# Attention loop reordered: queries first, probability copies behind the weight split, statistics two tiles ahead

**Profile.** How to read it: one execution, slowest core, us unless ns; L and a number is a source line. 1 busy time by engine, 2 the same in 40 slices (tenths; PEclk the granted TensorE clock), 3 DMA queues, 4 the chain that set the end, 5 groups by cost and what they waited for, 6 DMA issues and landing times.

```text
span 406.9 us, 7827 instructions
## 1 busy us (share of the span) xinstructions
PE 390.4 (96%) x2132; PEld 332.1 (82%) x2132; DVE 340.1 (84%) x1036; ACT 113.5 (28%) x263; POOL 111.4 (27%) x165
## 2 busy tenths in 40 slices
PE   4789999999989999999999999999999999999996
PEld 4578989888978888888888888888888888888884
DVE  3898889899786888889897888989789897988875
ACT  3477888888932001000010100001000010100000
POOL 5563646556540220202112020220202112020200
PEclk9899999999999999999999999999999999999999
DMA  7900131232000000000000000000000000000000
GB/s 217 348 1 3 52 103 59 95 95 59 2 1 2 0 15 1 13 0 13 0 13 13 0 13 0 13 0 13 13 0 13 0 13 13 0 13 0 15 0 27
DMA packets 8612, 12.71 MB, mean 31 GB/s; under 512 B 1076, under 2 KB 5016, under 8 KB 8472
## 3 DMA queue, kind: packets, MB, share of 16 engines
q1 hardware_dynamic: 8040, 12.44, 9.2%
q10 hardware_dynamic: 560, 0.13, 0.1%
HBM read 10.47 MB, written 2.10 MB: 31 GB/s over the span
## 4 chain that ended last, share of the span: by engine, by line
PE 89%; DVE 4%; issue 3%; ACT 2%; DMA 1%; POOL 1%; ACTq 0%; DVEq 0%; POOLq 0%
PE banks L934 68%; PE banks L1011 5%; PE banks L1001 3%; PE banks L976 3%; PE banks L986 2%; PE banks L989 2%; PE banks L991 2%; PE banks L1051 1%; DMA bk_sb<-in_bk_dram 1%; PE banks L1059 1%; DVE q_hl L638 1%; PE banks L1041 1%; PE banks L1022 1%; PE banks L967 1%; DVE s_max L644 1%
## 5 line engine op out<-in xcount | busy, mean ns | idle before, releaser
L830 DVE SCALAR_TENSOR_TENSOR s_d<-banks,c_cur,s_d 128x256 f32<-128x256 f32 x165 | 72.6, 478 | 25.3 <-PE banks L934 22.2
L934 PE MATMUL banks<-w_h,xf_h 128*128 128x512 f32 x204 | 81.0, 397 | 0.0
L934 PE MATMUL banks<-w_l,xf_h 128*128 128x512 f32 x204 | 79.7, 391 | 0.0
L934 PE MATMUL banks<-w_h,xf_l 128*128 128x512 f32 x204 | 79.5, 390 | 0.0
L418 POOL TENSOR_TENSOR top_e<-euler,top_d 128x9 f32<-128x9 f32 x16 | 29.0, 1813 | 180.4 <-DVE top_d L780 180.4
L934 PE MATMUL banks<-w_h,h_h 128*128 128x512 f32 x180 | 73.0, 405 | 0.0
L934 PE MATMUL banks<-w_l,h_h 128*128 128x512 f32 x180 | 70.5, 391 | 0.0
L934 PE MATMUL banks<-w_h,h_l 128*128 128x512 f32 x180 | 70.1, 389 | 0.0
L830 DVE SCALAR_TENSOR_TENSOR sum<-banks,c_new,sum 128x256 f32<-128x256 f32 x160 | 66.2, 476 | 2.6 <-PE banks L934 2.5
L571 ACT ACTIVATE h_h<-banks 128x256 fp32r<-128x256 f32 x15 | 5.8, 386 | 156.4 <-PE banks L1059 156.4
L934 PEld LDWEIGHTS banks<-w_l,xf_h 128*128 128x128 f32 x204 | 38.3, 188 | 8.1
(11 more groups left out here) (128 smaller groups left out, 621.5 us busy)
## 6 DMA issues: line engine op xcount, KB each, us to landing
stage<-in_w_t_dram SPq DMA_DIRECT2D x12, 512.0 KB, 3.7
out_dram<-x_all SPq DMA_DIRECT2D x16, 128.0 KB, 1.9
x_all<-in_x_dram SPq DMA_DIRECT2D x1, 1024.0 KB, 7.8
x_all<-in_x_dram SPq DMA_DIRECT2D x1, 768.0 KB, 8.0
mask_all<-in_mask_dram SPq DMA_DIRECT2D x2, 256.0 KB, 5.2
x_all<-in_x_dram SPq DMA_DIRECT2D x2, 128.0 KB, 3.7
wk_sb<-in_wk_t_dram SPq DMA_DIRECT2D x1, 256.0 KB, 3.7
wq_sb<-in_wq_t_dram SPq DMA_DIRECT2D x1, 256.0 KB, 4.6
```

The lines of the kernel that those rows point to most:

```text
L830: dve.scalar_tensor_tensor(out=sums[e % 2][:, :], in0=product, scalar=weights[:, e:e + 1], in1=sums[e % 2][:, :], op0=ALU.mult, op1=ALU.ad ...
L934: ins = pe.matmul(dst, a(c), b(c), start=(i == 0), stop=(i == len(terms) - 1))
```

**Old kernel.**

- median of three runs: 410.0 us
- the profiled execution: time, span: 408.6 us, 406.9 us
- TensorE (PE) busy: 390.4 us, 96%
- VectorE (DVE) busy: 340.1 us, 84%
- ScalarE (ACT) busy: 113.5 us, 28%
- GpSimd (POOL) busy: 111.4 us, 27%
- share of TensorE on the chain that ended last: 89%

**Task.**

```python
# x: (2, 1024, 256), ctx: (2, 64, 256), mask: (2, 1024, 64)
n = layernorm(x)
q, k, v = n @ Wq.T + bq, ctx @ Wk.T + bk, ctx @ Wv.T + bv    # 16 heads of 16
p = softmax(where(mask == 0, -1e9, q @ k.T / sqrt(16)))
x = x + (p @ v) @ Wo.T + bo
n = layernorm(x); a = n @ P_w.T
C1, C2, C3 = (dense(softmax(top3(a @ U.T))) for U in (U1, U2, U3))
h = gelu(sum_e C1[:, e] * (n @ W1[e].T))                     # exact gelu
x = x + sum_e C2[:, e] * (h @ W2[e].T) + C3 @ b2
```

**Modification.** On TensorE a step now begins with the queries of tile t + 2; the transposition of the attended values comes ahead of that of the probabilities, and the transposition of the next normalised tile moves from behind the step to between the transposition of the probabilities and the weighing of the values. ScalarE adds the query bias at the head of the step, then splits a weight chunk, then copies the transposed probabilities. VectorE normalises tile t + 4 in place of t + 3 at the end of the step, and takes the statistics of tile t + 5. The prologue and the steps at either end follow suit.

```diff
--- before.py
+++ after.py
@@ -457,7 +457,7 @@
                     act.wait_ge(q_done, t)
                 nc.scalar.activation(xn_t[:, :, :], ps_x, ACT.Copy).then_inc(xt_copied, 1)
-            def q_high(t):
+            def q_biased(t):
                 act.wait_ge(q_done, t + 1)
                 if later(t, 1):
                     act.wait_ge(q_ready, t)
@@ -465,6 +465,8 @@
                 for c in range(C):
                     nc.scalar.activation(q[:, c, :], ps_q[:, c, :], ACT.Identity,
                                          bias=bq_sb[:, c:c + 1]).then_inc(q_copied, 1)
+            def q_high(t):
                 act.wait_ge(q_copied, C * t + C)
                 if later(t, 1):
                     act.wait_ge(s_done, t)
@@ -513,49 +515,49 @@
                     nc.scalar.activation(kt_hh[half * HALF:(half + 1) * HALF, :, group, :].bitcast(F32R),
                                          kt[group * HALF:(group + 1) * HALF, :, :], ACT.Copy).then_inc(kt_hh_set, 1)
             act.wait_ge(bq_in, 16)
+            q_biased(0)
             q_high(0)
             copy_xt(1)
+            q_biased(1)
             q_high(1)
+            copy_xt(2)
             exp_scores(0)
-            copy_xt(2)
+            q_biased(2)
+            copy_pt(0)
+            q_high(2)
             act.wait_ge(o_in, 16)
             nc.scalar.activation(wo_h[:, :, :], wo_sb[:, :, :], ACT.Copy).then_inc(wo_hi, 1)
+            copy_xt(3)
+            exp_scores(1)
             act.wait_ge(ffn_in, 80)
             act.wait_ge(consts_set, 12)
             for i in range(3):
                 r = slice(i * ROW, i * ROW + EXPERTS)
                 nc.scalar.activation(b2_hhl[r, :], b2_sb[r, :], ACT.Copy).then_inc(b2_hi, 1)
-            copy_pt(0)
-            q_high(2)
-            exp_scores(1)
-            copy_xt(3)
-            def attention(t):
+            def split_weights(g, r):
+                act.wait_ge(w_in[r], g * 16 + 16)
+                nc.scalar.activation(w_h[:, g * RING + r, :, :], stage[:, r, :, :], ACT.Copy).then_inc(w_hi, 1)
+            def attention(t, g=None, r=None):
+                q_biased(t + 2)
+                if r is not None:
+                    split_weights(g, r)
                 copy_pt(t)
                 a_high(t - 1)
                 q_high(t + 2)
+                if not isinstance(t, int) or t < T - 3:
+                    copy_xt(t + 3)
                 exp_scores(t + 1)
-            def split_weights(g, r):
-                act.wait_ge(w_in[r], g * 16 + 16)
-                nc.scalar.activation(w_h[:, g * RING + r, :, :], stage[:, r, :, :], ACT.Copy).then_inc(w_hi, 1)
             attention(1)
-            copy_xt(4)
             with act.Fori(0, CHUNKS // RING - 1) as g:
                 for r in range(RING):
-                    attention(g * RING + (r + 2))
-                    split_weights(g, r)
-                    copy_xt(g * RING + (r + 5))
+                    attention(g * RING + (r + 2), g, r)
             for r in range(RING):
-                attention(T - 2 - RING + r)
-                split_weights(CHUNKS // RING - 1, r)
-                if r < RING - 1:
-                    copy_xt(T + 1 - RING + r)
+                attention(T - 2 - RING + r, CHUNKS // RING - 1, r)
             copy_xf(0)
             copy_pt(T - 2)
             a_high(T - 3)
@@ -726,33 +728,37 @@
             subtract_max(1)
             normalise1(3)
             q_low(2)
+            stats1(4)
             dve.wait_ge(g_done, 1)
             dve.tensor_copy(router_w[:, :, :], ps_g).then_inc(setup_dve, 1)
             divide_by_sum(0)
-            stats1(4)
+            normalise1(4)
+            stats1(5)
             dve.wait_ge(b2_hi, 3)
             r = slice(2 * ROW, 2 * ROW + EXPERTS)
             dve.tensor_tensor(b2_hhl[r, :], b2_sb[r, :], b2_hhl[r, :].bitcast(F32),
                               ALU.subtract).then_inc(setup_dve, 1)
-            def attention(t):
+            def attention(t, ahead=2):
                 max_scores(t + 1)
                 subtract_max(t + 1)
                 a_low(t - 1)
-                normalise1(t + 3)
                 q_low(t + 2)
                 divide_by_sum(t)
                 add_attention(t - 1)
+                if ahead > 0:
+                    normalise1(t + 4)
+                if ahead > 1:
+                    stats1(t + 5)
             attention(1)
-            stats1(5)
             dve.wait_ge(x_in[3], 16)
-            with dve.Fori(2, T - 4) as t:
+            with dve.Fori(2, T - 5) as t:
                 attention(t)
-                stats1(t + 4)
+            attention(T - 5, ahead=1)
             stats2(0)
-            attention(T - 4)
+            attention(T - 4, ahead=0)
             normalise2(0)
             def xf_low(t):
@@ -1100,36 +1106,36 @@
             values_project(1)
             router_weights()
             transpose_x(2)
+            queries(2)
             scores(1, 0)
             pe.wait_ge(setup_dve, V_SET)
             transpose_probs(0)
-            queries(2)
+            transpose_x(3)
             weigh_values(0, 0)
-            transpose_x(3)
-            def attention(t, b, b_next):
+            def attention(t, b, b_next, ahead=True):
+                queries(t + 2)
                 scores(t + 1, b_next)
+                transpose_a(t - 1)
                 transpose_probs(t)
-                transpose_a(t - 1)
-                queries(t + 2)
+                if ahead:
+                    transpose_x(t + 3)
                 weigh_values(t, b)
                 output_project(t - 1)
             attention(1, 0, 0)
-            transpose_x(4)
             pe.wait_ge(kbd_set, 3)
             pe.wait_ge(mask_set, 1)
             pe.wait_ge(setup_dve, SETUP)
             with pe.Fori(2, T - 3) as t:
                 attention(t, t // TPB, (t + 1) // TPB)
-                transpose_x(t + 3)
-            attention(T - 3, BATCH - 1, BATCH - 1)
+            attention(T - 3, BATCH - 1, BATCH - 1, ahead=False)
             transpose_xf(0)
             scores(T - 1, BATCH - 1)
```

**Outcome.** Change in run time: +0.63%.

The changed kernel takes 411.86 us in the median of five runs (411.71 to 412.89), the kernel before beside it 409.94 us (408.70 to 410.05): ratio 1.0063, 95% interval 1.0047 to 1.0079, so it is slower by about 0.6% by the ratio over all the runs; the two medians alone are 0.47% apart. The forecast was 410.6 us, within half a per cent. One thing is needed to read these numbers: executions of the kernel before fall into two groups some 1.5 us apart (of 28 runs, 12 took 408.3 to 409.0 us and 16 took 409.8 to 410.2), and the profiled execution of before, 408.6 us, lies in the lower group. The two profiled spans, 406.9 and 410.0 us, are therefore further apart than the medians.

A forecast was written before the change was run, and what follows sets the result against it. The prediction took TensorE to set the pace of the attention loop. Its terms, -1.4 (head wait) + 2.0 (copy) + 1.0 (prologue) - 0.9 (behind the loop), gave +0.7 us: 410.6 us, range 408.2 to 412.6.

The forecast's parts named there:

- The loss in the prologue: Prologue: tile 3's transposition ahead of weighing the first tile's values waits for its normalised input; TensorE idles, net about +1.0 us.
- The step that failed: Prologue: tile 3's normalised input comes only behind a maximum and a subtraction, at about 26 us, so TensorE idles longer.
- The gain at the head of the step: Loop: the scores' wait for the queries' low part goes, at most 0.13 us in each of 11 steps, -1.4 us.
- the 57.57 us over nine steps: Loop before the change: time from second to last shown head, 6.40 us a step, against 6.27 without a wait.
- The cost of the uncovered copy: Loop: only one short transposition covers the probabilities' copy before weighing; 0.15 to 0.2 us a step, about +2 us.
- The gain behind the loop: Output projection: its 0.99 us wait for the attended values' low part shrinks as VectorE arrives earlier; 0.8 to 0.9 us back.
- The sum: Whole kernel: -1.4 + 2.0 + 1.0 - 0.9, or +0.7 us, predicted 410.6 us.
- The likeliest outcome: Whole kernel: time within half a per cent, chance 0.65; faster 0.15, slower 0.20.

**Why the prediction was right in its range and wrong in the prologue.**

The changed kernel is slower because two losses outweigh two gains. The largest single cost is in the loop: with the queries gone from their place, one short transposition is left to cover the copy of the probabilities, and TensorE loses 0.22 us a step, 2.4 us in eleven, where the queries at the head of the step gain 1.6. With a second transposition put back to cover the copy, and nothing else changed, the kernel took 408.86 us, ratio to before 0.9993 (0.9976 to 1.0009): no loss is left, as the gains then pay for what the prologue still costs. This cost was forecast. The loss that the forecast had wrong is in the prologue, +2.60 us where +1.0 was forecast. The change takes the statistics two tiles ahead of the norm. To fill that lead, VectorE normalises tile 4 and takes the statistics of tile 5 before it may start the maximum of tile 2.

All stretches here are from one profiled execution of each kernel. That of the kernel before took 406.9 us from end to end and that of the changed kernel 410.0; the medians, 409.94 and 411.86 us, are closer.

- **The loss in the prologue, forecast as +1.0 us, was +2.60 us, and its mechanism was wrong.** The forecast had TensorE lose time because transposing normalised tile 3 now stands ahead of weighing tile 0's values. That wait is there, 2.10 us, but the order by itself costs nothing: from the maximum of tile 1 to the end of step t = 1 it was 12.28 us with the old order put back, and 12.28 us with the new order in an execution whose clock stayed up. The kernel before took 11.05. The step that failed looked for what blocks TensorE first and did not add up VectorE's queue: from one maximum to the next it grew from 6.54 to 8.30 us, by 1.76, which is 0.73 of normalising, 0.63 of statistics, 0.27 of waiting for GpSimd and small rests. With the two pieces of work moved behind the maximum, and tile 0's values weighed first, the 12.28 us became 11.16: about 1.1 us are VectorE's. The changed kernel itself took 13.27, because the granted clock fell to the lower level behind TensorE's wait: another 1.0 us, for which the forecast had no term. The remaining 0.5 us, most of it ahead of the maximum of tile 1, was not taken apart.
- **The gain at the head of the step, forecast as 0.13 us in each of eleven steps, was right.** With the copy of the probabilities covered, a step takes 6.30 us where it took 6.44 before: 0.14 us, 1.6 us in eleven. The wait for VectorE's low part, which showed at four heads between 40 and 104 us with 0.8 us in all, is gone; the rest of the 1.6 us was not taken apart. One reading was off without effect: the 57.57 us over nine steps run from the first of the three shown heads, not from the second.
- **The cost of the uncovered copy, forecast as 0.15 to 0.2 us a step, was right in kind and slightly small.** A step with one short transposition between the probabilities and the weighing takes 6.52 us, with two 6.30: 0.22 us, 2.4 us in eleven.
- **The gain behind the loop, forecast as 0.8 to 0.9 us, was 0.40 us.** The wait of 0.99 us for the low part of the attended values went, as forecast. But the first step behind the eleven has no tile left to transpose, so no transposition at all covers the copy, and TensorE stood 0.40 us there; the forecast had counted the copy for eleven steps only.
- **The sum, +0.7 us forecast and +1.9 us measured in the medians,** has the right sign. (Added to 410.0 us it makes 410.7, not the 410.6 us that was stated.) The two terms of the loop were close, the gain behind it came to half, and the prologue missed by 1.6 us. That the time still lies inside 408.2 to 412.6 us is owed to the width of that range and not to the prologue's mechanism. The likeliest outcome, no change beyond half a per cent, was at the edge: 0.63% by the ratio, 0.47% by the medians.

How the two pieces of VectorE's work show in the time is less certain than in the traces. Put alone into the kernel before, ahead of the maximum of tile 2, they raised it from 408.54 to 411.64 us, ratio 1.0055 (1.0036 to 1.0073); but there VectorE waits 1.00 us for GpSimd, where it waits 0.27 us in the changed kernel, and in the profiled execution the clock fell later on. Moved behind the maximum in the changed kernel, with tile 0's values weighed first, the ratio to before was 1.0041 (1.0028 to 1.0055); with tile 0's values weighed first alone it was 1.0058 (1.0036 to 1.0081), and the intervals overlap.

How much of a run's time the lower clock takes stays partly open. All five runs of the changed kernel have a mean granted clock of 0.990 to 0.992, so none shows what it takes at a higher one. In ten runs with TensorE's wait filled by other matmuls, the four at 0.990 or 0.991 took 1.7 us more than the six at 0.994 to 0.999. Of 28 runs of the kernel before, the six at 0.996 or more took 408.3 to 408.6 us, but those at 0.990 to 0.992 took anything from 408.5 to 410.2, so the mean clock alone does not order them.

**What to carry to other kernels.**

A software pipeline's deeper lead has to be filled once, in the prologue, and each engine's queue there is to be added up like a step of the loop: work that is free inside the loop may stand there in front of what the other engines wait for, as these two pieces did in front of the maximum of tile 2. When an independent instruction is moved out from between a producer and a consumer, ask what now covers the copy between the two; here one transposition of 0.22 us made the difference of 0.22 us a step. Removing the wait that the profile shows first is no proof: here, with TensorE's 2.10 us for tile 3 gone, it stood 1.36 us for VectorE further on.

**What the runs showed of the hardware.**

The low part of the queries took VectorE 1.94 us for two instructions in the changed kernel's prologue (25.52 to 27.46) and 0.85 us in the loop, while GpSimd split the output weights from 25.91 to 27.19. In the kernel before, GpSimd ran that split from 24.68 to 25.95, and there the normalising of tile 3 took 1.38 us (24.71 to 26.09) that takes 0.40 us in the changed kernel. The Trainium skill, page "SBUF — State Buffer", section "SBUF: two separate sides", says that VectorE, for some of its instructions, and GpSimd share a pair of ports as an exclusive lock, held for a whole instruction by whichever starts first. The traces agree, since VectorE's instruction ends 0.27 us and 0.14 us behind GpSimd's.

The same wait did not always bring the clock down. In the changed kernel TensorE stood 2.10 us and the granted clock fell to 0.50 some 2 us later; with the reordered transpositions in the loop, whose prologue is the same, it stood 2.10 us as well and the clock stayed at 1.00. The first rise of the clock differed too. In 14 to 20 us, in stretches of 2 us, the granted clock was 0.50, 0.74 and 1.00 in the changed kernel, and 0.50, 0.50 and 0.53 in the kernel that weighs tile 0's values first. The two programs are the same up to there, and the maximum of tile 1 came 1.36 us later in the second. The Trainium skill, page "TensorE: Matmul & The Clock Gate", section "What's actually happening", says that one kernel starts with a different number of matmuls at the lower level from run to run; these two executions agree with that.
